# Attention pooling on eight cores: the softmax's inverse sum spread as a 201st column and taken as the products' factor

**Profile.** One profiled execution on the slowest core, in us unless ns is written; L12 is line 12 of the kernel. 1 busy time (PEld: TensorE's weight loads), 2 busy tenths in 40 slices (PEclk: granted clock), 3 DMA queues, 4 the chain that ended last, 5 costly groups with the idle time before them and its releaser, 6 DMA issues.

```text
span 110.5 us, 5187 instructions; the slowest of 8 cores (109.4 to 110.5 us)
## 1 busy us (share of the span) xinstructions
PE 104.7 (95%) x2046; PEld 66.5 (60%) x2046; DVE 83.3 (75%) x368; ACT 83.3 (75%) x229; POOL 71.7 (65%) x84
## 2 busy tenths in 40 slices
PE   4969997999999999999999999999999999999991
PEld 2336664666556666666666666666666665665860
DVE  1453225778998888998888898888888988877451
ACT  5036875979697979899797979797979889695451
POOL 0029999989896959595959778695959598000000
PEclk9999999999999999999999999999999999999999
DMA  3899997556444344445455444444443566640023
GB/s 83 205 277 260 310 322 226 149 148 159 120 125 139 122 125 141 140 147 150 155 148 154 151 153 137 115 126 117 142 141 133 142 196 208 205 177 10 0 71 97
DMA packets 6546, 16.93 MB, mean 153 GB/s; under 512 B 974, under 2 KB 2126, under 8 KB 6222
## 3 DMA queue, kind: packets, MB, share of 16 engines
q1 hardware_dynamic: 6522, 16.60, 50.8%
HBM read 16.09 MB, written 0.51 MB: 150 GB/s over the span
## 4 chain that ended last, share of the span: by engine, by line
PE 87%; DMA 6%; DVE 3%; issue 1%; SPq 1%
PE head_ps L345 23%; PE pair_ps L379 20%; PE pair_ps L387 15%; PE out_ps L401 13%; PE tail_ps L353 9%; DMA keys<-keys_t 6%; PE pair_ps L449 3%; PE pair_ps L414 2%; DVE product L654 1%; DVE pieces L637 1%; PE head_ps L428 1%; DVE rest_of L630 1%; SPq L231 0%; SPq L227 0%; PE tail_ps L441 0%
## 5 line engine op out<-in xcount | busy, mean ns | idle before, releaser
L654 DVE CUSTOM_DVE_ANT_0 product<-pair_ps,keys 128x200 f32<-128x200 f32 x104 | 31.8, 363 | 7.4 <-PE pair_ps L414 7.4
L269 POOL TENSOR_TENSOR w_scaled<-w,q 128x384 f32<-128x384 f32 x30 | 24.9, 830 | 19.1 <-DVE pieces L637 11.7
L274 POOL TENSOR_TENSOR w_own<-w_scaled,w_key 128x384 f32<-128x384 f32 x30 | 30.5, 1016 | 2.4
L520 ACT ACTIVATE h<-pair_ps,q 128x200 f32<-128x200 f32 x60 | 22.4, 424 | 11.6 <-PE pair_ps L387 11.6
L345 PE MATMUL head_ps<-keys,w_own 64*64 64x200 f32 x496 | 28.5, 342 | 1.6 <-DMA keys<-keys_t 0.9
L379 PE MATMUL pair_ps<-h,w 64*64 64x200 f32 x512 | 27.9, 330 | 0.1
L608 DVE TENSOR_SCALAR h<-head_ps,head_bias 128x200 f32<-128x200 f32 x62 | 23.4, 419 | 5.7 <-PE head_ps L345 5.6
L503 ACT ACTIVATE h<-head_ps,head_bias 128x200 f32<-128x200 f32 x62 | 23.2, 425 | 3.6 <-PE head_ps L345 1.6
L345 PEld LDWEIGHTS head_ps<-keys,w_own 64*64 64x64 f32 x496 | 16.0, 132 | 12.9 <-issue 10.1
L379 PEld LDWEIGHTS pair_ps<-h,w 64*64 64x64 f32 x512 | 19.5, 132 | 3.0 <-issue 0.7
L387 PE MATMUL pair_ps<-tails,w 32*128 32x200 f32 x256 | 20.0, 380 | 0.0
(11 more groups left out here) (57 smaller groups left out, 66.1 us busy)
## 6 DMA issues: line engine op xcount, KB each, us to landing
keys<-keys_t SPq DMA_DIRECT2D x32, 400.0 KB, 3.7
rows<-key_rows SPq DMA_DIRECT2D x3, 800.0 KB
late_out<-pooled_late SPq DMA_DIRECT2D x2, 128.0 KB, 2.0
w<-first SPq DMA_DIRECT2D x1, 148.0 KB, 2.4
c<-rest SPq DMA_DIRECT2D x1, 145.0 KB, 6.9
late_out<-pooled_late SPq DMA_DIRECT2D x2, 64.0 KB, 1.6
q<-second SPq DMA_DIRECT2D x1, 113.5 KB, 4.6
w<-third SPq DMA_DIRECT2D x1, 96.0 KB, 5.8
```

The lines of the kernel that those rows point to most:

```text
L269: nc.gpsimd.tensor_tensor(w_scaled[:], w1_prod[:, None, :].broadcast_to(shape), q_all[:, g, :, None].broadcast_to(shape), ALU.mult).then_i ...
L274: nc.gpsimd.tensor_tensor(w_own[:, g % OWN_SLOTS], w_scaled[:], w_key[:, None, :].broadcast_to(shape), ALU.add).then_inc(own_step, 1)
L520: nc.scalar.activation(h2[:, g % H2_SLOTS, p], bank_of(p)[:, 0:T], ACT.Relu, bias=b2_col).then_inc(h2_ready, 1)
L654: last = nc.vector.tensor_tensor_reduce(out=product[:, g % 2, p], in0=shared(p), in1=keys[:, g, p], scale=1.0, scalar=0.0, op0=ALU.mult, o ...
```

**Starting point.**

| | before |
|---|---|
| time, median of 3 runs | 112.38 us (111.85 to 112.48) |
| the profiled execution, its own time | 112.38 us |
| its span, slowest of 8 cores | 110.5 us (109.4 to 110.5) |
| TensorE busy | 104.7 us (95%) |
| VectorE busy | 83.3 us (75%) |
| ScalarE busy | 83.3 us (75%) |
| GpSimd busy | 71.7 us (65%) |
| chain that ended last, by engine | PE 87%, DMA 6%, DVE 3% |
| from one octet's L345 to the next one's, 41.86 to 68.59 us | 2.97 us |

**Reference program.**

```python
q = jnp.broadcast_to(query[:, None, :], keys.shape)          # B 2048, T 200, E 64
din_all = jnp.concatenate([q, keys, q - keys, q * keys], axis=-1)
h = jax.nn.relu(jnp.einsum('btd,dh->bth', din_all, W1) + b1)  # 80 units
h = jax.nn.relu(jnp.einsum('btd,dh->bth', h, W2) + b2)        # 40 units
logits = jnp.einsum('btd,dh->bth', h, W3) + b3
scores = jnp.transpose(logits, (0, 2, 1))
mask = (jnp.arange(T)[None, :] < seq_len[:, None])[:, None, :]
scores = jax.nn.softmax(jnp.where(mask, scores, MASK_VAL), axis=-1)
out = jnp.squeeze(jnp.matmul(scores, keys), axis=1)
return jnp.concatenate([out, query], axis=-1)
```

**Modification.** The reciprocal of the softmax's sum is taken as soon as a group's exponentials are there, and written beside them as column 201. It goes through both cuts and through the spreading matmul, so it arrives in PSUM on every partition, and the product instruction takes it from there as its `scale` operand instead of the constant 1.0. The spread of all inverses, the two multiplications at the end and the fp32 selector are gone. On ScalarE the exponentials stand between the two halves of the first ReLU. The keys are asked for four octets ahead instead of six. Of the last group's results only the rows that the output needs are stored, in four stores instead of two.

```diff
-KEYS_AHEAD = 6
+KEYS_AHEAD = 4
...
-        expo = sbuf("expo", [128, T])
+        expo = sbuf("expo", [128, T + 1])
...
+        def inverse_of(p):
+            return bank_of(p)[:, SHARED_AT + T:SHARED_AT + T + 1]
...
-            sp.wait_ge(divided, 2)
+            sp.wait_ge(pool_ready, SHARED)
             sp.dma_start(pooled_out, pooled[:]).then_inc(pool_out, 16)
...
             sp.wait_ge(late_act_out, 2)
-            sp.dma_start(late_out[:, LATE - 1, late_columns(0)], pooled_late[:, LATE - 1, late_columns(0)]
-                         ).then_inc(late_stored, 16)
+            for j in range(SIDES):
+                at = slice(E * j, E * (j + 1))
+                sp.dma_start(late_out[j::QUAD, LATE - 1, at], pooled_late[j::QUAD, LATE - 1, at]).then_inc(late_stored, 16)
             sp.wait_ge(late_ready, 2)
-            sp.dma_start(late_out[:, LATE - 1, late_columns(1)], pooled_late[:, LATE - 1, late_columns(1)]
-                         ).then_inc(late_stored, 16)
+            for j in range(SIDES, MOST * SIDES):
+                at = slice(E * j, E * (j + 1))
+                sp.dma_start(late_out[j::QUAD, LATE - 1, at], pooled_late[j::QUAD, LATE - 1, at]).then_inc(late_stored, 16)
...
-                    last = nc.tensor.matmul(shared(p), share_pieces[quad, o].rearrange("j s e -> j (s e)"),
-                                            pieces[quad], start=True, stop=True, skip_group_check=True)
+                    last = nc.tensor.matmul(bank_of(p)[:, SHARED_AT:SHARED_AT + T + 1],
+                                            share[quad, o].rearrange("j s e -> j (s e)"), pieces[quad], start=True, stop=True, skip_group_check=True)
...
-            inverses_out(0)
             layer2_tails(LAST)
-            inverses_out(1)
...
-                heads(step)
+                heads(step, 0)
                 for k in masked_at(step):
                     exponentials(k)
+                heads(step, 1)
...
-                dve.wait_ge(exp_ready, k + 1)
+                dve.wait_ge(inv_ready, k + 1)
                 nc.vector.scalar_tensor_tensor(rest_of[:], high(expo[:]), less_high, expo[:], ALU.mult, ALU.add
                                                ).then_inc(rest_ready, 1)
...
+            def inverse(k):
+                dve.wait_ge(exp_ready, k + 1)
+                nc.vector.reciprocal(expo[:, T:T + 1], total[:, k:k + 1]).then_inc(inv_ready, 1)
...
-                        out=product[:, g % 2, p], in0=shared(p), in1=keys[:, g, p], scale=1.0,
+                        out=product[:, g % 2, p], in0=shared(p), in1=keys[:, g, p], scale=inverse_of(p),
...
-            def divide(c):
-                dve.wait_ge(pool_ready, SHARED)
-                dve.wait_ge(inv_done, 2)
-                sums = pooled[:].rearrange("p (k o) (r c) -> p c r o k", o=MOST, r=2)[:, c]
-                inverse = head_ps[:, c, 0:2 * MOST * GROUPS].rearrange(
-                    "p (r o k) -> p r o k", r=2, o=MOST)[:, :, :, 0:GROUPS - LATE]
-                nc.vector.tensor_tensor(sums, sums, inverse, ALU.mult).then_inc(divided, 1)
...
                 heads(step)
-                if step == LAST - 1:
-                    inverses(0, GROUPS - LATE)
+                for k in masked_at(step):
+                    if late(k) < 0:
+                        inverse(k)
...
             layer2_half(LAST)
-            divide(0)
-            divide(1)
```

More of the change, by code:

```diff
@@ L50 @@
 PICK_AT = IOTA_AT + T
-PIECE_AT = PICK_AT + MOST * SIDES
-TURN_AT = PIECE_AT + MOST * SIDES + 2
+TURN_AT = PICK_AT + MOST * SIDES + 2
 REST = TURN_AT + PAIRS * MOST * SIDES
@@ L89, in build @@
         neg_top = sbuf("neg_top", [128, 1])
-        expo = sbuf("expo", [128, T])
+        expo = sbuf("expo", [128, T + 1])
         total = sbuf("total", [128, GROUPS])
[L92 to L96, removed]
+        inv_late = sbuf("inv_late", [128, LATE])
+        rest_of = sbuf("rest_of", [128, T + 1])
+        pieces = sbuf("pieces", [128, T + 1], BF16)
+        share = sbuf("share", [128, MOST, SIDES, E], BF16)
         product = sbuf("product", [128, 2, PAIRS, T])
@@ L111, in build @@
         iota = c[:, IOTA_AT:PICK_AT]
-        ident = c[:, PICK_AT:PIECE_AT].rearrange("p (o s) -> p o s", o=MOST)
-        signs = c[:, PIECE_AT:TURN_AT - 2].rearrange("p (o s) -> p o s", o=MOST)
+        signs = c[:, PICK_AT:TURN_AT - 2].rearrange("p (o s) -> p o s", o=MOST)
         less_high, last_piece = c[:, TURN_AT - 2:TURN_AT - 1], c[:, TURN_AT - 1:TURN_AT]
@@ L145, in build @@
         inv_ready = sem("inv_ready")
-        inv_done = sem("inv_done")
         rest_ready = sem("rest_ready")
         pieces_ready = sem("pieces_ready")
-        divided = sem("divided")
         share_done = sem("share_done")
@@ L160, in build @@
         pool_out = sem("pool_out")
+        late_inv = sem("late_inv")
         last_total = sem("last_total")
@@ L195, in shared @@
             return bank_of(p)[:, SHARED_AT:SHARED_AT + T]
-        def inverses_of(p, o):
-            at = GROUPS * (MOST * (p // 2) + o)
-            return head_ps[:, p % 2, at:at + GROUPS - LATE]
+        def inverse_of(p):
+            return bank_of(p)[:, SHARED_AT + T:SHARED_AT + T + 1]
         def high(x):
@@ L250, in _ @@
             sp.wait_ge(late_act_out, 2)
-            sp.dma_start(late_out[:, LATE - 1, late_columns(0)], pooled_late[:, LATE - 1, late_columns(0)]
-                         ).then_inc(late_stored, 16)
+            for j in range(SIDES):
+                at = slice(E * j, E * (j + 1))
+                sp.dma_start(late_out[j::QUAD, LATE - 1, at], pooled_late[j::QUAD, LATE - 1, at]).then_inc(late_stored, 16)
             sp.wait_ge(late_ready, 2)
-            sp.dma_start(late_out[:, LATE - 1, late_columns(1)], pooled_late[:, LATE - 1, late_columns(1)]
-                         ).then_inc(late_stored, 16)
-            sp.wait_ge(late_stored, 16 * (LATE + 1))
+            for j in range(SIDES, MOST * SIDES):
+                at = slice(E * j, E * (j + 1))
+                sp.dma_start(late_out[j::QUAD, LATE - 1, at], pooled_late[j::QUAD, LATE - 1, at]).then_inc(late_stored, 16)
+            sp.wait_ge(late_stored, 16 * (LATE - 1 + MOST * SIDES))
             sp.wait_ge(pool_out, 16)
@@ L283, in shares @@
                 pool.wait_ge(rest_in, 16)
-                nc.gpsimd.tensor_copy(share_pieces[:], signs[:, :, :, None].broadcast_to([128, MOST, SIDES, E])
-                                      ).then_inc(share_ready, 1)
-                nc.gpsimd.tensor_copy(share[:], ident[:, :, :, None].broadcast_to([128, MOST, SIDES, E])
+                nc.gpsimd.tensor_copy(share[:], signs[:, :, :, None].broadcast_to([128, MOST, SIDES, E])
                                       ).then_inc(share_ready, 1)
@@ L497, in _, with heads @@
             nc.scalar.activation(no_use[:], idle[:, 0:1], ACT.Exp)
[L499 to L506, removed]
+            def heads(g, col):
+                if col == 0:
+                    act.wait_ge(head_done, g + 1)
+                    wait(act, h2_done, g - H1_SLOTS + 1)
+                done = nc.scalar.activation(
+                    h1[:, g % H1_SLOTS, 0, col], head_banks(g)[:, 0, T * col:T * (col + 1)],
+                    ACT.Relu, bias=head_bias[:, 0, g, col:col + 1])
+                if col == 1:
+                    done.then_inc(h1_act, 1)
             def tails_out(g):
@@ L535, in exponentials @@
                     wait(act, rest_ready, k)
-                out = expo[:] if late(k) < 0 else expo_late[:, late(k)]
+                out = expo[:, 0:T] if late(k) < 0 else expo_late[:, late(k)]
                 nc.scalar.activation(out, neg_score[:], ACT.Exp, bias=neg_top[:, 0:1], scale=-1.0,
@@ L568, in _ @@
                     tails_out(step - 1)
-                heads(step)
+                heads(step, 0)
                 for k in masked_at(step):
                     exponentials(k)
+                heads(step, 1)
             def late_out(n, columns):
                 act.wait_ge(late_pooled, n + 1)
-                act.wait_ge(inv_ready, n + 2)
+                act.wait_ge(late_inv, n + 1)
                 nc.scalar.activation(pooled_late[:, n, columns], late_bank(n)[:, columns], ACT.Copy,
-                                     scale=inv_total[:, GROUPS - LATE + n:GROUPS - LATE + n + 1]
+                                     scale=inv_late[:, n:n + 1]
                                      ).then_inc(late_act_out, 1)
@@ L638, in second_cut, with late_inverse @@
                                                ).then_inc(pieces_ready, 1)
-            def inverses(start, stop):
-                if stop < GROUPS:
-                    dve.wait_ge(exp_ready, stop)
+            def inverse(k):
+                dve.wait_ge(exp_ready, k + 1)
+                nc.vector.reciprocal(expo[:, T:T + 1], total[:, k:k + 1]).then_inc(inv_ready, 1)
+            def late_inverse(k):
+                if k < GROUPS - 1:
+                    dve.wait_ge(exp_ready, k + 1)
                 else:
```

(15 more changed lines are left out.)

**Effect.** New time over old: 1.0487, so slower.

The changed kernel took 117.47 us (median of 6 runs), the kernel before 112.43 us in the same comparison (median of 6 runs): a ratio of 1.0487, with a 95% interval of 1.0427 to 1.0547. It is slower by about 5 us. The profiled execution took 118.68 us, the longest of the six, with spans of 115.0 to 116.9 us over the cores (before 109.4 to 110.5 us).

A forecast was written before the change was run, and what follows sets the result against it. It took TensorE's gapless octets of 2.97 us, with a loop through VectorE nearly as long, as the bound. 112.4 + 4.2 (products) - 0.5 (spread) + 0.1 (stores) gave about 116.2 us, range 111.9 to 117.6 us.

The forecast's parts named there:

- the direction: Whole kernel: slower at a chance of 0.77, within 0.5% at 0.08, faster at 0.15.
- the main cause: Main loop: products fetching a per-partition factor lengthen the loop through VectorE, 3.9 to 5.2 us over 26 octets.
- the last stores: End of the kernel: four stores issued one after another by one queue, 0 to 0.4 us more, +0.1 in the sum.
- the slack of the loop: Main loop, from the last product's sum to the next octet's second-layer weight load: 0.00 to 0.04 us an octet.
- The size of the fetch: VectorE's products: a factor from PSUM adds 45 to 56 ns each, 0.18 to 0.22 us for four in a row.
- The missing spread: Last octet, second layer to its ReLU: without the spread of the inverses about 0.5 us comes back.
- the rest: Early reciprocals in VectorE's gap before the products, the 201st column, keys asked four octets ahead: no change.

**Why the direction and the main cause were right and the time too low.**

The forecast was 116.2 us, slower, with 117.6 us as its upper end. The kernel took 117.47 us. By its ratio to the kernel before it is 5.5 us slower (4.8 to 6.1 us), while 3.8 us had been forecast; on the 112.4 us from which the forecast started that is 117.9 us, just above its upper end. The step that failed is the last stores: 0.1 us in the sum, 1.2 us measured. A second step, the slack of the loop, was read wrongly too, and did no harm by luck.

**The main cause, as forecast.** The factor that is fetched for each partition makes each product 428 ns long instead of 363 ns. Four of them in a row stand in a loop that is as long as TensorE's own work: spread, products, next octet's second layer. An octet takes 3.14 us instead of 2.97 us; over some 25 octets that is 4.2 us, and the last octet begins 4.33 us later on core 1. With the constant 1.0 put back and all else left, a product took 362 ns and an octet 2.97 us. With nothing but a fetched factor added to the kernel before, a product took 424 ns, an octet 3.12 us, and the kernel was slower by 2.8% (2.1 to 3.5%). It is thus the operand, not the reciprocals, the wider matmul or ScalarE's order.

**The size of the fetch and the slack, both off, in opposite ways.** The prediction took 45 to 56 ns a product from a pair of other VectorE instructions, and 0.00 to 0.04 us of slack from the 0.06 us between the last sum and the weight load of the next layer. It is 65 ns a product, 0.26 us for four, of which 0.17 us reached the octet: 0.09 us was slack. The 0.06 us is not slack but the least distance of the two: it is the same in the changed kernel, where TensorE truly waits. The slack was in the next row of the trace: the matmuls began 0.15 us after their weight load, as the earlier layer's still ran. With the factor on two of the four products only, 0.12 us more of products lengthened the octet by 0.03 us, from 2.97 to 3.00 us; again 0.09 us is swallowed. The two errors nearly cancel, and that is luck: 0.15 to 0.2 us an octet was forecast and 0.17 us measured.

The Trainium skill, page "Vector Engine (DVE) Microarchitecture Reference", section 5.2, puts built-in VectorE instructions with one or two sources at 1.0417 ns a column and about 75 ns beside. The product is recorded here as a custom instruction, and before the change the trace agrees with that figure all the same: products start every 0.286 us, and 200 columns make 0.208 us of it, which leaves 78 ns. With the fetched factor they start every 0.35 us, which leaves 142 ns.

**The last stores: the step that failed.** The prediction gave four stores in place of two 0 to 0.4 us, and 0.1 us in its sum. They cost 1.21 us on core 1: from VectorE's last instruction to the end of the span it is 3.29 us instead of 2.08 us (3.3 to 3.8 us instead of 2.0 to 2.3 us over all cores). A store of four rows, 1 KB, takes 0.50 to 0.60 us to issue, where one of all 128 rows, 64 KB, took 0.33 to 0.45 us. The pair that does not need VectorE holds the queue 0.79 us past the end of VectorE's last instruction, and only then come the two that do. With the two stores put back in the changed kernel the distance is 2.0 to 2.1 us on its two quickest cores; that is read from the trace, and no comparison of times confirms it. This term is the largest part of the miss.

**The missing spread: right where it was read, smaller in the sum.** The last octet's second layer to its ReLU is 1.52 us instead of 1.98 us, 0.46 us less, where 0.5 us had been forecast. But the part of the kernel from the last octet's first layer to VectorE's last instruction got only 0.14 us shorter on core 1 and 0.28 us on the quickest core, as the longer products still hold TensorE once there. With the factor a constant again this part was 0.46 us shorter than before on the quickest core.

**No change from the rest, as forecast.** With the factor, the stores and the keys' distance all put back, the kernel took 0.9964 of the kernel before (0.9918 to 1.0010).

**What stays open.** On some cores TensorE pauses for 0.2 to 1.2 us in the last 20 us, with nothing that releases it in the trace. It adds up to 2 us to a core's span. The change is not needed for it: the kernel before with nothing but the SBUF factor on two products has it on five cores. Nor are the later keys shown as the cause: with the keys asked for six octets ahead the DMA engines are quiet by about 107 us and the pauses were still there. What the traces do show is the place. In the seven of the eight traces that have them, the pauses of 0.2 us and more stand ahead of the same matmuls: the last 3 of the 16 of the second layer behind the last octet's first layer, or a place 125 matmuls later or 126 earlier. These are from the kernel before with the SBUF factor on two products (core 4) and from the changed kernel (core 7):

```profile
102.35 0.55 PE L379 MATMUL pair_ps<-h,w 64*64 64x200 f32 x3 [0.98 <-issue]
```

```profile
104.25 0.55 PE L374 MATMUL pair_ps<-h,w 64*64 64x200 f32 x3 [0.60 <-issue]
```

That speaks for something bound to places in TensorE's instruction stream rather than for a wait for data, but no run tested it. The pauses also blur the comparison of times in the experiments, beside which the kernel before took 115.0 and 114.9 us.

**What to carry to other kernels.**

Folding a division into an instruction that runs anyway is not free when the constant becomes an operand that is fetched per partition: on VectorE it cost 61 to 65 ns an instruction, and it counts once per instruction, so 104 times here against two instructions of 0.2 us at the end. Before adding to a loop between two engines, look for its slack in the distance from the weight load to its matmuls as well as in the distance from the release to the load, and take off the part of the latter that is there even when the engine truly waits (0.06 us here). And do not shrink the last stores by cutting them into more: on core 1 the span ended 1.65 us after the last issue with 64 KB in it and 1.46 us after it with 1 KB, while each issue cost about half a microsecond.

**What the runs showed of the hardware.**

- A per-partition factor in the fused multiply-and-sum of 128x200: 363 ns with a constant, 424 ns from SBUF, 428 ns from PSUM.
- A store of 4 strided rows of 64 floats took 0.50 to 0.60 us to issue (core 1); one of 128 rows of 128 floats 0.33 to 0.45 us in the kernel before, and 1.2 to 1.7 us on three cores of one run.
- From the last product's sum to the weight load that it releases are 0.06 us, with slack in the loop and without.
- The kernel before took 112.4 us in one comparison and 115.0 and 114.9 us in two others, on two chips. In the traces the granted clock was full while TensorE worked, but for one core in each of two runs, the changed kernel with the factor 1.0 and that with two stores. There TensorE had worked for 0.4 us or less between 8 and 10 us, the granted clock was 0.50 (1.2 GHz) from 10 to 12 us in the one and from 12 to 14 us in the other, and the core's last octet began 1.6 to 3.1 us after those of the other cores.
